# A third query buffer, regrouped matmuls, an earlier projection and GpSimd operations of one head in a top-k attention

### Which function is being tuned?

```python
# H = 32 query heads, HKV = 8 key heads, HD = 16, S = 512 here
q, k, v = x @ Wq.T, x @ Wk.T, x @ Wv.T          # by heads; k, v repeated 4 times
qr, kr = apply_rope(q), apply_rope(k)
draft = einsum('bhqd,bhkd->bhqk', qr, kr) + causal
num_remain = max(min(Sq, 128), Sq - int(Sq * 0.9))   # 128
mask = neg, and 0.0 at top_k(draft, num_remain), causal
attn = softmax(qr @ kr / sqrt(HD) + mask)
out = (attn @ v) @ Wo.T
x = layernorm(x + out)
```

### Which lines change?

The two query buffers become three (space taken from an array that was larger than its use), and a load waits for the lists of three half tiles back; the keys, loaded at the first half tiles of a batch, still wait for those of two back. The scores of two heads are issued in a row, then their two mask matmuls. A head's two lists are interleaved: the over list begins before the wait for the mark, and the two products of queries and keys come last, one behind the other. The projection of a finished tile is issued after the lists of head 11 instead of after the lists and the next scores. GpSimd scales four times one head instead of once four heads.

```diff
--- before.py
+++ after.py
@@ -69,7 +69,8 @@
             pass
 
         XT1 = ctx.enter_context(nc.sbuf_tensor("XT1", [P, 4096], F32R))
-        SG = ctx.enter_context(nc.sbuf_tensor("SG", [P, 8192], mybir.dt.bfloat16))
+        SG = ctx.enter_context(nc.sbuf_tensor("SG", [P, 4096], mybir.dt.bfloat16))
+        XT2 = ctx.enter_context(nc.sbuf_tensor("XT2", [P, 2048], F32R))
         AF = ctx.enter_context(nc.sbuf_tensor("AF", [P, 19300], F32))
         with nc.sbuf_tensor("AR", [P, 25600], F32R) as AR:
             pass
@@ -141,7 +142,8 @@
               "k": AR1[:, 4096:5120].rearrange("p (s c k) -> p s c k", s=2, c=DC),
               "v": AR1[:, 5120:6144].rearrange("p (s c k) -> p s c k", s=2, c=DC),
               "o": AR1[:, 6144:10240].rearrange("p (s h k) -> p s h k", s=2, h=4)}
-        qst = XT1.rearrange("p (r h k) -> p r h k", r=2, h=16)
+        qst = [v.rearrange("p (h k) -> p h k", h=16)
+               for v in (XT1[:, 0:2048], XT1[:, 2048:4096], XT2)]
         above = SG[:, 0:1536].rearrange("p (r k) -> p r k", r=3)
         less_big = SG[:, 1536:2048]
         ident_b, big_b, negbig_b = SG[:, 2048:2176], SG[:, 2176:2304], SG[:, 2304:2432]
@@ -961,7 +963,7 @@
 
 
         A1 = names("a1", "raw_qkv", "raw_wo", "wq_hi", "wq_lo", "wk_hi", "wk_lo", "wv_hi", "wv_lo", "wo_hi", "wo_lo",
-                   "tables", "vproj", "v", "vz", "stored0", "stored1", "kst0", "kst1", "qst0", "qst1", "mask", "mask_r",
+                   "tables", "vproj", "v", "vz", "stored0", "stored1", "kst0", "kst1", "qst0", "qst1", "qst2", "mask", "mask_r",
                    "ring_full", "ring_free", "kneg", "above", "tiny", "stat", "nmax", "thr", "acc", "cut", "tau",
                    "flag_ps", "exp", "final", "rinv", "pnorm", "turned", "pt", "pv", "o_hi", "o_lo", "yproj", "yadd")
         R1 = names("r1", "proj", "swap", "cos", "sin", "rot", "hi", "lo")
@@ -1026,9 +1028,11 @@
             for x in range(NB):
                 n, i, hf, W = tile_of(x)
                 b = n // QT
-                if x >= 2:
-                    sp.wait_ge(A1["ring_full"], keys_read(x - 2))
+                if x >= 3:
+                    sp.wait_ge(A1["ring_full"], keys_read(x - 3))
                 if n % QT == 0:
+                    if x >= 2:
+                        sp.wait_ge(A1["ring_full"], keys_read(x - 2))
                     for low in (0, 64):
                         for a, s in enumerate((0, 1, 0)):
                             src = scr[b, 4, s].rearrange("(c h) t -> c h t", c=HD1)
@@ -1038,8 +1042,8 @@
                     for j in range(2):
                         for a, s in enumerate((0, 0, 1)):
                             src = scr[b, 2 * hf + j, s].rearrange("(c h) t -> c h t", c=HD1)
-                            sp.dma_start(f32(qst[low + a * HD1:low + (a + 1) * HD1, x % 2, 8 * j:8 * j + 8]),
-                                         src[:, :, i * P:(i + 1) * P]).then_inc(A1[f"qst{x % 2}"], 16)
+                            sp.dma_start(f32(qst[x % 3][low + a * HD1:low + (a + 1) * HD1, 8 * j:8 * j + 8]),
+                                         src[:, :, i * P:(i + 1) * P]).then_inc(A1[f"qst{x % 3}"], 16)
 
         def pe_attn1(pe):
             for r in range(NI):
@@ -1071,30 +1075,32 @@
                 n, i, hf, W = tile_of(x)
                 if q == 0:
                     pe.wait_ge(A1[f"kst{hf}"], 96 * (n // QT + 1))
-                    pe.wait_ge(A1[f"qst{x % 2}"], 16 * 12 * (x // 2 + 1))
-                for h in range(4 * q, 4 * q + 4):
-                    dst = slot(scored(x, h))
-                    nc.tensor.matmul(dst[:, 0:W], qst[0:48, x % 2, h, :], kst[0:48, 4 * hf + h // G1, 0:W],
-                                     start=True, stop=False)
-                    nc.tensor.matmul(dst[:, W - P:W], ident_r, mask_r, start=False, stop=True)\
-                        .then_inc(A1["ring_full"], 1)
+                    pe.wait_ge(A1[f"qst{x % 3}"], 16 * 12 * (x // 3 + 1))
+                for pair in range(2 * q, 2 * q + 2):
+                    two = (2 * pair, 2 * pair + 1)
+                    for h in two:
+                        nc.tensor.matmul(slot(scored(x, h))[:, 0:W], qst[x % 3][0:48, h, :],
+                                         kst[0:48, 4 * hf + h // G1, 0:W], start=True, stop=False)
+                    for h in two:
+                        nc.tensor.matmul(slot(scored(x, h))[:, W - P:W], ident_r, mask_r, start=False, stop=True)\
+                            .then_inc(A1["ring_full"], 1)
 
             def lists(x, h):
 
                 n, i, hf, W = tile_of(x)
-                q, k = qst[:, x % 2, h, :], kst[:, 4 * hf + h // G1, 0:W]
+                q, k = qst[x % 3][:, h, :], kst[:, 4 * hf + h // G1, 0:W]
                 mark = above[:, h % 3, 0:W]
-                pe.wait_ge(A1["above"], 16 * before(x) + h + 1)
-                dst = slot(listed(x, h, 0))
-                nc.tensor.matmul(dst[:, 0:W], negbig_b, mark, start=True, stop=False)
-                nc.tensor.matmul(dst[:, W - P:W], ident_r, mask_r, start=False, stop=False)
-                nc.tensor.matmul(dst[:, 0:W], q[0:48], k[0:48], start=False, stop=True).then_inc(A1["ring_full"], 1)
                 if h % 8 == 0:
                     pe.wait_ge(A1["kneg"], 2 * (n // QT) + hf + 1)
-                dst = slot(listed(x, h, 1))
-                nc.tensor.matmul(dst[:, 0:W], ident_b, less_big[:, 0:W], start=True, stop=False)
-                nc.tensor.matmul(dst[:, 0:W], big_b, mark, start=False, stop=False)
-                nc.tensor.matmul(dst[:, 0:W], q[64:112], k[64:112], start=False, stop=True).then_inc(A1["ring_full"], 1)
+                over = slot(listed(x, h, 1))
+                nc.tensor.matmul(over[:, 0:W], ident_b, less_big[:, 0:W], start=True, stop=False)
+                pe.wait_ge(A1["above"], 16 * before(x) + h + 1)
+                nc.tensor.matmul(over[:, 0:W], big_b, mark, start=False, stop=False)
+                under = slot(listed(x, h, 0))
+                nc.tensor.matmul(under[:, 0:W], negbig_b, mark, start=True, stop=False)
+                nc.tensor.matmul(under[:, W - P:W], ident_r, mask_r, start=False, stop=False)
+                nc.tensor.matmul(under[:, 0:W], q[0:48], k[0:48], start=False, stop=True).then_inc(A1["ring_full"], 1)
+                nc.tensor.matmul(over[:, 0:W], q[64:112], k[64:112], start=False, stop=True).then_inc(A1["ring_full"], 1)
 
             def values(x, q):
 
@@ -1132,13 +1138,13 @@
 
             for x in range(-1, NB + 2):
                 xp = x - 1
-                if 0 <= xp < NB and tile_of(xp)[1] > 0:
-                    for h in range(16):
+                for h in range(16):
+                    if 0 <= xp < NB and tile_of(xp)[1] > 0:
                         lists(xp, h)
+                    if h == 11 and xp >= 1 and (xp - 1) % 2:
+                        project((xp - 1) // 2)
                 if x + 1 < NB:
                     scores(x + 1, 0)
-                if xp >= 1 and (xp - 1) % 2:
-                    project((xp - 1) // 2)
                 if 0 <= xp < NB and tile_of(xp)[1] > 0:
 
                     pe.wait_ge(A1["cut"], before(xp) + 1)
@@ -1264,9 +1270,11 @@
 
                 n, i, hf, W = tile_of(x)
                 pool.wait_ge(A1["rinv"], 4 * x + q + 1)
-                sl = P1[:, q % 2, :, 0:W]
-                nc.gpsimd.tensor_tensor(sl, sl, rinv1[:, 4 * q:4 * q + 4].unsqueeze(2).to_broadcast([P, G1, W]),
-                                        ALU.mult).then_inc(A1["pnorm"], 1)
+                for h in range(G1):
+                    sl = P1[:, q % 2, h, 0:W]
+                    last = nc.gpsimd.tensor_tensor(sl, sl, rinv1[:, 4 * q + h:4 * q + h + 1].to_broadcast([P, W]),
+                                                   ALU.mult)
+                last.then_inc(A1["pnorm"], 1)
 
             def negate(b, hf):
```

### What did one profiled run look like?

The page is one execution under the profiler, slowest core; times in us unless marked ns, Lnnn a source line. Parts: engine busy times, 40 slices in busy tenths (PEclk is TensorE's granted clock), DMA queues, the critical chain, the costliest instruction groups (busy, mean ns, idle before and its releaser), DMA issues. The chain is left out here.

```text
span 2551.1 us, 27638 instructions
## 1 busy us (share of the span) xinstructions
PE 2086.6 (82%) x8418; PEld 1441.7 (57%) x8426; DVE 1585.9 (62%) x3640; ACT 1180.7 (46%) x2963; POOL 792.5 (31%) x511
## 2 busy tenths in 40 slices
PE   6889999999986999878767688596679776966997
PEld 4777777777775788655334344333334433434786
DVE  3777777777776455653456688576567676842335
ACT  3555655665653333242625565444355366233221
POOL 3544544554542565432010011113000110222442
PEclk9999999999997999985565888767566777977999
DMA  3111111111101222133000000201000000000111
GB/s 141 31 70 54 52 63 53 52 70 46 60 26 53 99 99 93 62 102 55 1 13 13 13 12 2 25 3 23 13 13 4 10 13 13 1 13 29 50 49 46
DMA packets 48262, 104.72 MB, mean 41 GB/s; under 512 B 6032, under 2 KB 30992, under 8 KB 43664
## 3 DMA queue, kind: packets, MB, share of 16 engines
q1 hardware_dynamic: 48144, 103.40, 13.1%
HBM read 96.04 MB, written 7.34 MB: 41 GB/s over the span
## 5 line engine op out<-in xcount | busy, mean ns | idle before, releaser
L204 PE MATMUL PS<-XT,AR 128*128 128x512 f32 x2472 | 619.6, 406 | 25.6 <-POOL AR L811 12.3
L204 PE MATMUL PS<-AR 128*128 128x512 f32 (+2 forms) x2568 | 550.1, 369 | 25.0 <-POOL AR L321 13.1
L204 PEld LDWEIGHTS PS<-XT,AR 128*128 128x128 f32 x2472 | 470.8, 193 | 138.6 <-issue 16.4
L204 PEld LDWEIGHTS PS<-AR 128*128 128x128 f32 x2568 | 449.0, 195 | 119.5 <-POOL AR L321 16.1
L1268 POOL TENSOR_TENSOR AF<-AF 128x512 f32<-128x512 f32 (+3 forms) x64 | 148.5, 2321 | 987.9 <-DVE AF L1468 987.9
L1077 PE MATMUL PS<-AR,XT 48*128 48x128 f32 (+3 forms) x256 | 138.5, 541 | 230.7 <-issue 126.0
L1223 ACT ACTIVATE AF<-PS 128x512 f32<-128x512 f32 x160 | 91.6, 596 | 493.9 <-issue 298.2
L1410 DVE MAX8 BF<-PS 128x8 f32<-128x256 f32 (+2 forms) x384 | 208.0, 561 | 78.1 <-PE PS L1097 58.9
L1077 PEld LDWEIGHTS PS<-AR,XT 48*128 48x128 f32 x256 | 63.1, 247 | 281.6 <-issue 177.0
L1122 PE MATMUL PS<-AF,BF 128*128 128x512 f32 x320 | 190.4, 705 | 23.9 <-ACT AF L1223 23.9
L565 POOL TENSOR_TENSOR AF<-AF 128x512 f32<-128x512 f32 (+1 forms) x64 | 107.6, 1682 | 168.3 <-DVE AF L696 168.3
(11 more groups left out here) (173 smaller groups left out, 3564.3 us busy)
## 6 DMA issues: line engine op xcount, KB each, us to landing
AF<-in_mean_w SPq DMA_DIRECT2D x48, 448.0 KB, 3.3
AF<-in_ffn_w SPq DMA_DIRECT2D x14, 1536.0 KB, 6.6
AF<-in_attn_w SPq DMA_DIRECT2D x9, 1536.0 KB, 7.8
XT<-rope_scratch SPq DMA_DIRECT2D x192, 64.0 KB, 2.8
AF<-in_attn_w SPq DMA_DIRECT2D x9, 1024.0 KB, 5.0
AF<-in_ffn_w SPq DMA_DIRECT2D x11, 769.0 KB, 4.2
rope_scratch<-BF SPq DMA_DIRECT2D x20, 256.0 KB, 2.3
AR<-rope_scratch SPq DMA_DIRECT2D x24, 128.0 KB, 5.1
```

The source lines that it names most:

```text
L204: last = nc.tensor.matmul(dst, lhs(a, c), rhs(m, c), start=(first and k == 0), stop=(k == 3 * n - 1 and not more))
```

### How fast was the old version?

| | |
|---|---|
| median of three | 2530.96 us |
| profiled execution's own time | 2552.9 us |
| its span | 2551.1 us |
| TensorE busy | 2086.6 us, 82% |
| VectorE busy | 1585.9 us, 62% |
| ScalarE busy | 1180.7 us, 46% |
| GpSimd busy | 792.5 us, 31% |
| granted TensorE clock, mean | 0.839 |

### What happened to the run time?

Faster: a run takes 7.3% less time than it did.

The changed kernel took 2344.18 us (median of four, 2339.9 to 2347.59) against 2527.15 us in the same comparison: a ratio of 0.9272 with a 95% interval of 0.9232 to 0.9312, 183 us less. The forecast was 2410 us with a range of 2350 to 2455: right in direction, a third too small in size, and the time lies 6 us under the range.

What follows compares the result with a forecast made beforehand. It took neither engine as full in the second attention, TensorE and VectorE waiting for each other in turn. 2531 - 127 for waits + 9 for GpSimd = 2413 us, given as 2410, range 2350 to 2455.

Steps and rivals of the forecast that it cites:

- The query wait: Second attention, after a tile's lists: a third buffer ends TensorE's 9.74 us wait except in two tiles; 127 us net saved.
- Whose gain it was: VectorE's wait before the projection's output sum, 74.2 us in four waits, was put down to the queued query load and scores.
- The projection "moved, not saved": Projection of 4.30 us moves in among the lists, where TensorE sets the pace; 4 x 4.3 us taken off the gain.
- "The same work; I count nothing": New order of matmuls: same work, no term, some hope of shorter list steps and a higher clock.
- GpSimd (open): Four short scaling operations, 4.17 us against 3.60: at most 36 us over 64 quarters, mostly hidden; 9 us charged.
- The rival "clock": List phases: step unchanged, shorter only through no idle wait and higher clock; old order would stay 2340 to 2355 us.

### Why was the prediction right in direction and too small in size?

**The main cause.** The attention of the second layer lost time in two places of its twelve list tiles (half tiles with more than 128 keys). The stretch from VectorE's last pick to the flag's arrival, in which it waits for queries, scores and projection on TensorE (the cut's own 4.4 us a tile among it), fell from 230.5 to 83.3 us; and the list phases, from a tile's first mark to its last pick, fell from 390.4 to 341.1 us. The first was forecast nearly to size, the second not at all. The third buffer alone, with which queries load a tile earlier, gave 96 us (2441.3 against 2537.4 us); the new order of the list matmuls alone, in which two products run side by side, 54 us (2483.0); and the projection's place about 30 us (with it put back, 2380.1 against 2344.2 us). The scores issued in pairs were not run alone.

**The query wait (right).** The prediction read that TensorE stood about 10 us before the first score matmul of the next tile, since both query buffers were in use until the lists ended, and that a third buffer would end this in all but the two tiles where the keys are replaced. It did: 126.0 us in twelve waits became 30.9 in three, and the two tiles at the batch's change kept 14.5 and 16.5 us from cut to flag. The sum for the waits, 127 us plus the 23 us set against it for the moved projection (4 x 4.3 us in nine tiles, scaled to twelve), was 150; 147 came.

**Whose gain it was (wrong in part).** The prediction put the whole of VectorE's wait for the projected output down to the query load. With the buffer alone 60.7 us of wait to the cut stayed out of 119.4, since scores and projection still stood ahead of VectorE's add; it went only with the projection's new place (8.2 us). The two parts were needed together, and that the sum came right was luck in part: both were in the change.

**The projection "moved, not saved" (wrong).** It was charged 4.3 us in every second tile, 23 us in the sum, because TensorE paces the lists. With the new order TensorE is no longer the pace: it waited 57.4 us for VectorE to empty the ring. Putting the projection back outside shortened the list phases by 10.4 us and lengthened VectorE's wait to the cut by 50.5.

**"The same work; I count nothing" (the step that failed).** The new list order was given no term, only "some hope of shorter list steps and a higher clock". At the same clock, in a tile of 256 keys, a head's lists went from 1.99 to 1.37 us. The two products of queries and keys use 48 rows each, rows 0 to 47 and 64 to 111, and in the new order nothing stands between them, so they start in the same hundredth of a microsecond, and the next matmul starts 0.51 us later, as it did behind one of them before. With the mask matmul put between them they started 0.91 us apart, the step was 2.17 us and the kernel took 2405.6 us, against 2344.2; 0.50 us of that longer step is the second product, the rest lies among the matmuls of full height. The Trainium skill, "TensorE: Matmul & The Clock Gate", section "Part 3: Packing small matmuls — row/col tiling", states that small matmuls placed in different tiles of the array run at the same time, and that matmuls keep their program order; this trace agrees on both, with starts at 1313.96 for both products and no joint start once a matmul of the full height stands between.

The shorter step was worth something only where TensorE set the pace, in the six list tiles with a granted clock of 0.50 to 0.63 before: with the new order alone their list phases went from 215.4 to 145.4 us, while the other six, at 1.00, went from 175.0 to 179.2. The timeline of the kernel before could have priced it, by how long after the second product the next matmul starts. Near the low clock, 384 and 512 keys:

```profile
1952.74 0.69 PE L1097 MATMUL PS<-AR,XT 48*128 48x384 f32 x1
1953.36 0.50 PE L1089 MATMUL PS<-SG 128*128 128x384 bf16 x1
...
1692.16 0.79 PE L1097 MATMUL PS<-AR,XT 48*128 48x512 f32 x1
1692.89 0.61 PE L1089 MATMUL PS<-SG 128*128 128x512 bf16 x1
```

That is 0.62 and 0.73 us, and 0.51 at 256 keys (1353.34 to 1353.85). With 16 heads a tile, and four tiles of 256 keys, one of 384 and one of 512 near the low clock, an estimate is 16 x (4 x 0.51 + 0.62 + 0.73) = 54 us. That the order alone gave 54 us agrees in part by luck, since the granted clock rose in five of the six tiles as well.

**Sizes.** For the list phases the forecast comes to 390 + 23 = 413 us and the measurement is 341: 72 us. (Some 14 of them may be the spread between executions: the ninth list tile of the profile before took 39.8 us at a granted clock of 0.54, and 25.4 us at 1.00 with the buffer alone.) The other miss is in the stretch from the branch through the scaled products to the next scores: it was to grow by 9 us for GpSimd and shrank by 2.4 (377.7 to 375.3). The scores issued in pairs were in that stretch too and were not run alone, so how the two share in this is open.

**GpSimd (open).** The prediction charged 9 us for four short operations in place of a long one. The scaling as one operation instead of four gave 2337.5 against 2344.2 us, with overlapping intervals (0.9165 to 0.9275, and 0.9232 to 0.9312). Four operations of 512 elements were read at 4 x 1.04 us (4.16, written as 4.17); they took 4 x 1.108:

```profile
L1275 POOL TENSOR_TENSOR AF<-AF 128x512 f32<-128x512 f32 x64 | 68.8, 1108 | 260.4 <-DVE AF L1476 260.4
```

That is the changed kernel's group of GpSimd instructions (busy us, mean ns, idle before): 4.43 us against 3.60 for the one long operation before. Over all widths GpSimd's busy time in this scaling rose from 148.5 to 180.6 us, near the 36 us that the prediction gave as the most. That little of it reaches the kernel's time fits the charge; its size is not settled.

**The rival "clock".** That the list phases shrank only because no idle wait stands before them is refuted. With the buffer alone the query wait ahead of the second and the eighth list tile was gone, so that VectorE's wait to the cut of the tile ahead of them fell from 19.7 to 9.3 and from 19.1 to 9.9 us; and their list phases still took 30.7 and 27.9 us (30.9 and 28.8 before); with the order alone the waits were there and they took 22.1 and 22.2 us. In the seventh tile the order took 31 us to 22 at a granted clock of 0.54 and 0.56. What is not refuted is that a higher clock adds to it: in the ninth tile the full clock came with the buffer alone, and with the order alone five of the six slow tiles had a higher clock as well. How much of the 54 us is clock no run separates.

### What carries over to other kernels?

"The same matmuls in another order" is a term of its own: where two neighbours use disjoint row ranges, look at the starts in the timeline, and price the pair as one, in the stretches where that engine sets the pace and nowhere else. A wait that ends behind several things in a queue (load, scores, projection) is not worth its length for any one of them; ask what still stands in front after each part goes. And work charged to the engine that sets the pace becomes much cheaper (here 10 us for 23 charged) when another part of the same change takes the pace from that engine.

### What did the runs show that was not expected?

In the sixth list tile (512 keys) TensorE worked nearly without a gap and yet at about half clock, and with the new order it had gaps and the full clock. The view of windows, the kernel before:

```profile
1672.00:1721.00 49.00, 47.15 (x94) 15.86 (x96) 33.11 (x70) 23.38 (x83) 0.00 (x0) 0.53 0.00 0
```

With the new list order alone:

```profile
1655.00:1685.00 30.00, 20.62 (x94) 9.31 (x95) 29.90 (x70) 21.49 (x75) 0.00 (x0) 1.00 0.00 1
```

TensorE was in matmuls for 47.15 of 49 us at a granted clock of 0.53, and for 20.62 of 30 us at 1.00, the level of 2.4 GHz. In the fourth tile of the kernel before it was in matmuls for 24.61 of 26.00 us at 1.00. A TensorE whose busy time fills a stretch is thus no sign of either level. The order bought 19 us in this tile; overlap alone, at the low clock, would by the estimate from the second product's 0.73 us have bought 16 x 0.73 = 12. Why the clock was granted differently, with the same wait ahead, no run here shows.
